# A decoder block on eight cores: entry by quarters, maxima through one-hot matmuls and the stack, written-out orders, another end

## The chip, the cores and the metric

One Trainium2 chip, all 8 of its cores. Every core runs the same program on 8 of the 64 batch elements, with its own copy of the weights; they exchange nothing. The time is device microseconds of the slowest core. TensorE (PE), VectorE (DVE), ScalarE (ACT), GpSimd (POOL) and SyncE (SP, which here only issues DMAs) each run their own list of instructions in order and wait for each other by semaphores.

## The reference, cut to what matters

```python
x = x + attn(layernorm(x))          # 16 heads of 8, RoPE, ALiBi bias, causal mask, softmax; x is (64, 128, 128)
x = x + xattn(layernorm(x), ctx)    # one head, 120 keys, softmax((q K^T + mask) / sqrt(128)), V = ctx, out W^T + b
x = x + moe(layernorm(x))
def moe(x):
    scores = sigmoid(x @ router_w.T)            # 16 experts in 4 groups: the best 2 groups, of these the best 4
    combine = one_hot(topk_idx) * tw            # weights of the picked four, scaled to a sum of 2.5
    y = (silu(x @ gate_w[e]) * (x @ up_w[e])) @ down_w[e]   # for all 16 experts
    return sum_e(combine[:, e] * y[e]) + shared(x)          # and 2 shared ones, unscaled
```

## The kernel before, in words

A core has 8 batch elements of 128 tokens and 128 features, in two chunks of four (`NB = 4`, 512 columns). A written order of steps, `ORDER`, made by `schedule()`, is walked by every compute engine, which does its own part of each step. A step is a name and a number.

*Entry, per chunk.* A0: moments of x on DVE (`moments`), reciprocal root by a power on POOL. N1: normalise on DVE. A1: transposes on PE, copied by ACT to `xn1T`. AQ, AK: projections and rotation (two fp32 matmuls of 512 columns, three DVE instructions). A3, A4: q and k, fp32, are cut into three bf16 parts each (`split`) by ACT copies and subtractions on POOL (q) and DVE (k). AV: the values. SP then copies the parts by 12 DMAs into the chunk's `stacks`, where each head has rows for six products of parts, one group of rows for the position bias, and 64 rows for the causal mask. The mask rows are copied in by ACT, DVE and POOL (`fill`, 16 pieces of 64 x 2048 bf16 for the two chunks).

*Units.* A unit is four heads of one batch element, 32 in all. S: the scores into PSUM, and their maximum per row on DVE (`mx`). POOL multiplies a negated identity by the maxima, a 128 x 512 diagonal product `Dm`. T: PE multiplies `Dm` by ones, which spreads minus the maximum over the columns, and adds the transposed scores; ACT takes the exponential (`PT`). V: values times `PT`. S and T use two banks of PSUM each, in turn (`OTHER`).

*Chain, one per batch element*, after its fourth unit: Uc copy, C1 (transposes, division by the row sums), C2, C3 (output product, x1, moments), N2, C4, C5 (cross scores, mask, maximum and difference in three DVE steps), P2 (exponential), C6, C7 (x2, moments), N3. POOL makes the reciprocal roots and adds the bias.

*Experts, per chunk*, after L3 (transposes, fp32 cut into two fp32r parts) and the router (R, K0 to K3). 18 experts (`EXPERT_ORDER`: one shared, 15 routed, the other shared, the last routed). E: gate and up, three fp32r matmuls each; tanh on ACT; two DVE steps. F: the down product (four fp32 matmuls), scaled per token into `yw` by ACT, added to `x2` by POOL. E and F use second banks once the last unit is done (`SECOND`). W: the weights are cut into two fp32r parts, a copy on ACT and a subtraction on DVE, in six pieces. MK: the key mask, on DVE.

E.0 to E.17 are the first chunk's experts, E.18 to E.35 the second's. A chunk's result leaves by one DMA.

Of the kernel before, what the change touches and what calls it, by code (L numbers as in the profile page):

```python
# [68 lines left out]
LAST_AFTER = (("L3", 6), ("R", 3), ("K0", 1), ("K1", 5), ("K2", 5), ("K3", 5))
TAIL_TICKS = 1  # L70


ENTRY = (("A0 N1 A1", 0), ("A0", 1), ("AQ AK A3 A4 AV", 0), ("N1 A1", 1), ("W", 0))
BEHIND = {0: (("AQ", 1), ("AK", 1)), 1: (("A3", 1), ("AV", 1)), 2: (("A4", 1), ("W", 1)), 3: (("VW", 0), ("MK", 0), ("W", 2)),
          4: (("VW", 1),), 5: (("W", 3),), 7: (("W", 4),), 9: (("W", 5),)}


def schedule():

    order, second = [], []
    for names, c in ENTRY:
        order += [(name, c) for name in names.split()]

    chains, experts = [], []

    def spread(steps, i):
        return [place for name, after in steps for place in [(None, i)] * (after - 1) + [(name, i)]]

    def tick():
        for chain in list(chains):
            step = chain.pop(0)
            if step[0]:
                order.append(step)
                if step[0] == "R":
                    m = step[1]  # L100
                    run = [("E", m * ALL_E)]
                    for i in range(ALL_E):
                        run += [("E", m * ALL_E + i + 1)] if i < ALL_E - 1 else []
                        run.append(("F", m * ALL_E + i))
                    experts.append(run)
            if not chain:
                chains.remove(chain)

    def expert(tail):

        if not experts:
            return
        run = experts[0]
        if run[0][0] == "E":
            order.append(run.pop(0))
            second.append(tail and len(second) % 2)
            tick()
        if run and run[0][0] == "F":
            order.append(run.pop(0))
        if not run:  # L120
            experts.pop(0)

    n = 0
    while n < UNITS + V_LAG or chains or experts:
        tail = n >= UNITS + V_LAG
        if n < UNITS:
            order.append(("S", n))
            order.extend(BEHIND.get(n, ()))
        tick()
        if T_LAG <= n < UNITS + T_LAG:  # L130
            order.append(("T", n - T_LAG))
        tick()
        expert(tail)
        tick()
        if V_LAG <= n < UNITS + V_LAG:
            v = n - V_LAG
            order.append(("V", v))
            if v % UB == UB - 1:
                g = v // UB
                last = g // NB == CHUNKS - 1  # L140
                chain = spread(LAST_CHAIN if last else CHAIN, g)
                if g % NB == NB - 1:
                    chain += spread(LAST_AFTER if last else AFTER, g // NB)
                chains.append(chain)
        tick()
        for _ in range(TAIL_TICKS if tail else 1):
            tick()
        n += 1
    return order, second
# [849 lines left out]
```

## Time and profile before

| | |
|---|---|
| median of 2 runs | 215.32 us (214.8 to 215.84) |
| the profiled execution | 215.26 us, of which the slowest core's span is 213.3 us |
| spans of the 8 cores | 210.6 to 213.3 us, granted clock 0.899 to 0.914 |
| busy: PE, DVE, ACT, POOL | 173.5, 159.4, 114.5, 113.0 us |

The span is that of the program's instructions on one core; the rest is around them. Busy shares are means over stages with different limits, so they are read by stage. A granted clock of 1.00 is TensorE's 2.4 GHz, 0.50 its 1.2 GHz.

### The profile page before, as it was taken

The page shows a single profiled execution, that of the slowest core. Times are in us where ns is not written, and L with a number is a line of the kernel's source. Part 1 is how long each engine was busy: PE and PEld are TensorE (multiplying, and loading weights), DVE is VectorE, ACT ScalarE, POOL GpSimd, SP SyncE. Part 2 cuts the span into 40 slices and gives each one's busy share as a digit, 9 for nine tenths or more (in the row PEclk, how much of TensorE's full clock was granted, in tenths as well). Part 3 has the DMA queues.
Part 4 walks back from the last instruction along what each step waited for, and adds up shares of the span by engine and source line. Part 5 has one row for each costly group of instructions (what it writes and reads, how often), then busy time and mean ns, then how long its engine had stood idle before and what let it go on. Part 6 is the DMA issues. An engine that isn't in the chain of part 4 may idle for free.

```text
span 213.3 us, 3692 instructions; the slowest of 8 cores (210.6 to 213.3 us)
## 1 busy us (share of the span) xinstructions
PE 173.5 (81%) x1247; PEld 131.2 (62%) x1247; DVE 159.4 (75%) x375; ACT 114.5 (54%) x282; POOL 113.0 (53%) x112
## 2 busy tenths in 40 slices
PE   8584029836897999999959979999965999999980
PEld 6342024633465666767647768889745888888870
DVE  4737974969769999997999977985998556556550
ACT  7513802374444655556616557677641467766752
POOL 5182931291856877885252455546341355465472
PEclk9959755997579999999979999999995899999998
DMA  4972559865100000000000000000000100000001
GB/s 75 236 249 78 154 136 259 263 127 132 47 3 0 3 3 0 5 3 0 0 0 3 0 2 5 0 0 0 3 0 0 49 0 3 3 0 0 3 0 49
DMA packets 7698, 10.09 MB, mean 47 GB/s; under 512 B 1584, under 2 KB 6896, under 8 KB 7280
## 3 DMA queue, kind: packets, MB, share of 16 engines
q1 hardware_dynamic: 7680, 9.86, 17.6%
q8 instruction: 10, 0.16, 0.3%
q14 instruction: 8, 0.07, 0.1%
HBM read 6.19 MB, written 0.52 MB: 31 GB/s over the span
## 4 chain that ended last, share of the span: by engine, by line
PE 42%; DVE 33%; issue 12%; ACT 6%; POOL 4%; DMA 1%; POOLq 1%; DVEq 0%
PE pV L910 6%; PE pY L910 5%; DVE stacks L344 5%; DVE mx L646 3%; DVE th L737 3%; PE pX L748 2%; DVE xn1T L743 2%; DVE xn L575 2%; POOL Dm L430 2%; PE pV L834 2%; DVE sd L667 2%; PE pH L897 2%; PE pU L897 1%; PE pU L898 1%; PE pH L898 1%
## 5 line engine op out<-in xcount | busy, mean ns | idle before, releaser
L430 POOL TENSOR_TENSOR Dm<-late_sb,mx 128x512 fp32r<-128x512 f32 x32 | 34.6, 1085 | 33.1 <-DVE mx L646 30.9
L450 POOL TENSOR_TENSOR xw<-kr,xw 128x512 f32<-128x512 f32 x18 | 23.0, 1278 | 27.8 <-ACT kr L548 27.8
L450 POOL TENSOR_TENSOR xw<-qr,xw 128x512 f32<-128x512 f32 x18 | 23.0, 1276 | 19.6 <-ACT qr L548 14.5
L548 ACT ACTIVATE kr<-pV,comb 128x128 f32<-128x128 f32 x64 | 18.3, 368 | 16.7 <-PE pV L910 16.5
L910 PEld LDWEIGHTS pY<-w_d,xn1T 128*128 128x128 f32 x160 | 20.5, 191 | 2.6 <-DVE xn1T L743 1.2
L910 PE MATMUL pV<-w_d,xn1T 128*128 128x128 f32 x128 | 18.1, 286 | 4.7 <-DVE xn1T L743 4.7
L910 PE MATMUL pY<-w_d,xn1T 128*128 128x128 f32 x160 | 21.2, 275 | 0.7 <-DVE xn1T L743 0.7
L496 ACT ACTIVATE PT<-pT 128x512 f32<-128x512 f32 x18 | 10.7, 597 | 20.6 <-PE pT L823 20.5
L548 ACT ACTIVATE qr<-pY,comb 128x128 f32<-128x128 f32 x56 | 16.0, 368 | 10.1 <-PE pY L910 10.1
L910 PEld LDWEIGHTS pV<-w_d,xn1T 128*128 128x128 f32 x128 | 17.2, 199 | 6.6 <-DVE xn1T L743 5.5
L737 DVE SCALAR_TENSOR_TENSOR th<-th,pH 128x512 f32<-128x512 f32 x20 | 13.7, 683 | 8.8 <-ACT th L536 8.8
L737 DVE SCALAR_TENSOR_TENSOR th<-th,pS 128x512 f32<-128x512 f32 x16 | 11.0, 687 | 11.1 <-ACT th L536 11.0
L393 POOL TENSOR_TENSOR rstd<-veps,mhalf 128x1 f32<-128x1 f32 (+1 forms) x18 | 11.2, 624 | 10.5 <-DVE veps L571 10.5
L834 PE MATMUL pV<-PT,Vs 128*9 128x128 f32 x256 | 13.7, 289 | 3.3 <-ACT PT L496 3.2
L743 DVE SCALAR_TENSOR_TENSOR xn1T<-th,pU 128x512 f32<-128x512 f32 x20 | 13.7, 687 | 0.7
L748 PE MATMUL pH<-q_sb,xn 128*128 128x128 f32 x8 | 2.0, 395 | 14.6 <-DVE xn L575 14.6
L536 ACT ACTIVATE th<-pH 128x512 f32<-128x512 f32 x20 | 12.2, 609 | 2.3 <-PE pH L899 2.1
L344 DVE COPY stacks<-mask_sb 64x2048 bf16<-64x2048 bf16 x7 | 10.6, 1555 | 2.8 <-DMA mask_sb<-mask_rows_dram 2.8
L646 DVE TENSOR_REDUCE mx<-pS 128x4 f32<-128x512 f32 x18 | 12.3, 685 | 0.2
L743 DVE SCALAR_TENSOR_TENSOR xn1T<-th,pT 128x512 f32<-128x512 f32 x16 | 11.0, 687 | 0.5
L646 DVE TENSOR_REDUCE mx<-pH 128x4 f32<-128x512 f32 x14 | 9.5, 680 | 2.2 <-PE pH L809 2.2
L536 ACT ACTIVATE th<-pS 128x512 f32<-128x512 f32 x16 | 9.8, 613 | 1.7 <-DVE xn1T L743 1.5
(173 smaller groups left out, 456.3 us busy)
## 6 DMA issues: line engine op xcount, KB each, us to landing
stacks<-split SPq DMA_DIRECT2D x24, 128.0 KB
gate_raw<-gate_dram SPq DMA_DIRECT2D x1, 1152.0 KB, 12.6
up_raw<-up_dram SPq DMA_DIRECT2D x1, 1152.0 KB, 14.3
w_d<-down_dram SPq DMA_DIRECT2D x1, 1152.0 KB, 19.2
xl<-x_dram SPq DMA_DIRECT2D x2, 256.0 KB, 5.8
stacks<-bias_rows_dram SPq DMA_DIRECT2D x2, 256.0 KB
out_dram<-xw SPq DMA_DIRECT2D x2, 256.0 KB, 2.4
ctxs<-ctxT_dram SPq DMA_DIRECT2D x1, 480.0 KB, 10.2
```

Of the source, the lines that this page charges most:

```text
L344: engine_copy(dst, src).then_inc(s.filled[c], 1)
L393: return pool.tensor_tensor(dst, var, mhalf[:, 0:var.shape[1]], ALU.pow)
L430: pool.tensor_tensor(Dm[:, i % 2], nidf.unsqueeze(1).broadcast_to([128, HU, SEQ]), mx[:, i % 2, :].unsqueeze(2).broadcast_to([128, HU, SEQ ...
L450: pool.tensor_tensor(so_far, yw[i % 2], so_far, ALU.add).then_inc(s.acc_ok, 1)
L496: act.activation(PT[:, i % 2, :], T_BANK[OTHER[i]][:, :], ACT.Exp).then_inc(s.p_ok, 1)
L536: act.activation(th[:, i % 2, :], H_BANK[SECOND[i]][:, :], ACT.Tanh, scale=0.5).then_inc(s.th_ok, 1)
L548: last = act.activation(yw[i % 2][:, q, :], bank[:, q * SEQ:(q + 1) * SEQ], ACT.Copy, scale=comb[:, m, q, e:e + 1])
L646: dve.reduce_max(mx[:, i % 2, :], S_BANK[OTHER[i]][:, :].rearrange("p (j k) -> p j k", j=HU), AX.X).then_inc(s.mx_ok, 1)
L737: dve.scalar_tensor_tensor(act_a[:, i % 2, :], th[:, i % 2, :], 1.0, H_BANK[SECOND[i]][:, :], ALU.add, ALU.mult).then_inc(s.a_ok, 1)
L743: dve.scalar_tensor_tensor(gb[:, i % 2, :], act_a[:, i % 2, :], 0.5, U_BANK[SECOND[i]][:, :], ALU.mult, ALU.mult).then_inc(s.g_ok, 1)
L834: last = pe.matmul(pV[j * TILE:j * TILE + VC, u * SEQ:(u + 1) * SEQ], Vs[:, b // NB, b % NB, u * HU + j, :], PT[:, i % 2, j * SEQ:(j + 1) ...
L910: last = pe.matmul(Y_BANK[SECOND[i]][:, q * SEQ:(q + 1) * SEQ], gb[:, i % 2, q * SEQ:(q + 1) * SEQ], w_d[:, e, :], start=True, stop=True)
```

## The change

- The entry goes by quarters of two batch elements (`QB = 2`). The x loads come in four, the first ahead of all; part of the q and k constants is loaded by ACT's queue, `ctx` earlier. Plain and swapped projections share a bank. There are three stack buffers of a quarter each, so the fourth quarter waits for T.7; the mask copies are 12, on ACT and DVE only. Each DMA into a stack now brings the q part and the k part of a product together, six for a quarter.
- The maxima of a batch element (16 heads) are gathered in `mx` twice (POOL copy), transposed at once (step M), and made into a bf16 high and low part by ACT and DVE (`nm`). For the first four batch elements T adds them by a matmul with a one-hot column (`of_head`) per head; for the others ACT issues a DMA (MD) that puts them into two rows of the stack's bias group. The diagonal products, the product with ones and the second S and T banks are gone.
- C5 is one `tensor_tensor_reduce` (sum, scaling, minimum), P2 takes its result as bias; the masks, W's subtraction, the addition of epsilon and the reciprocal of the cross sums move to POOL.
- The four compute engines have orders of their own, written out as tables. In PE's, KW.n stands for n filler matmuls of 256 columns with ones, whose result nobody reads (62 in all, and the 15 of 512 columns at the start as before).
- The second banks of E and F serve the second chunk only, at every second expert.
- The last expert is a shared one. DVE adds it to `x2` from PSUM in two halves, which two DMAs (SP, ACT) take out.

The diff, cut to what the text speaks of:

```diff
...
-PAIRS = [(0, 0), (0, 1), (0, 2), (1, 0), (1, 1), (2, 0)]
+PAIRS = [(0, 0), (0, 1), (1, 0), (1, 1), (0, 2), (2, 0)]
...
-FILLS = 4
+FILLS = 2
...
-EXPERT_ORDER = [EXPERTS, *range(EXPERTS - 1), EXPERTS + 1, EXPERTS - 1]
+EXPERT_ORDER = [EXPERTS, *range(EXPERTS), EXPERTS + 1]
...
+TENSOR_ORDER = steps("""
+    A1.0 KW.3 AK.0 AQ.0 KW.8 A1.1 KW.7 AK.1 AV.0 AQ.1 KW.3 A1.2 VW.0 AV.1 AQ.2 AK.2 A1.3 KW.7 S.0 VW.1 S.1 KW.5 S.2 AQ.3 S.3 AK.3 S.4 M.0 KW.4 S.5 T.0
...
+VECTOR_ORDER = steps("""
+    A0.0 FL.2 N1.0 FL.3 A0.1 FL.6 AK.0 AQ.0 N1.1 A3.0 A0.2 A0.3 A4.0 AK.1 N1.2 N1.3 AQ.1 A3.1 FL.7 FL.10 AQ.2 AK.2 S.0 A4.1 S.1 S.2 A3.2 S.3 S.4 M.0
...
+SECOND = [i >= ALL_E and i % 2 for i in range(CHUNKS * ALL_E)]
...
+            load(0)
+            sp.dma_start(mask_sb[:, :, :], mask_rows).then_inc(s.mask_in, 16)
+            load(1)
...
+            act.dma_start(q_sb[:, 0:FIRST_Q], q_side[:, 0:FIRST_Q]).then_inc(s.qa_in, 16)
+            act.dma_start(k_sb[:, 0:FIRST_K], k_side[:, 0:FIRST_K]).then_inc(s.ka_in, 16)
...
+                if step == "M":
+                    pool.wait_ge(s.mx_ok, (i + 1) * UB)
...
+                    pool.tensor_copy(mx[:, g, HEADS:], mx[:, g, 0:HEADS]).then_inc(s.twice_ok, 1)
...
-                    pool.tensor_tensor(Dm[:, i % 2], nidf.unsqueeze(1).broadcast_to([128, HU, SEQ]),
-                                       mx[:, i % 2, :].unsqueeze(2).broadcast_to([128, HU, SEQ]), ALU.mult).then_inc(s.d_ok, 1)
...
+                    dve.scalar_tensor_tensor(nm[0:2 * HEADS, g, :], high[:, g, :], of_high, max_T(i), ALU.mult, ALU.subtract).then_inc(s.nm_ok, 1)
...
+                    dve.tensor_tensor_reduce(sm[:, g], pX[g][:, 0:KEYS], kmask[:, i, :], -XSCALE, TAKEN, ALU.add, ALU.min, smax[:, one]).then_inc(s.sd_ok, 1)
...
+                if step == "F":
+
+                    dve.wait_ge(s.y_ps, i + 1)
+                    dve.wait_ge(s.acc_ok, i)
+                    for p in range(2):
+                        half_of = x2[:, i // ALL_E * NB + p * QB:i // ALL_E * NB + (p + 1) * QB, :]
+                        y = Y_BANK[SECOND[i]][:, p * QW:(p + 1) * QW].rearrange("p (b d) -> p b d", b=QB)
+                        dve.tensor_tensor(half_of, y, half_of, ALU.add).then_inc(s.last_ok, 1)
...
+                        if b < BY_CHOICE:
+
+                            pe.matmul(cols, of_head[0:ROWS, h:h + 1].broadcast_to([ROWS, SEQ]), nm[0:ROWS, b % 2, :], start=True, stop=False)
...
```

How the instructions stand. First PE at the entry, from the first transposes on, before (L748 is a transpose, L778 and L779 the projections, L784 the values, L809 the scores of a unit):

```order
L748 MATMUL pH<-q_sb,xn 128x128 x4
L778 MATMUL pU<-xn1T,q_sb 128x512
L779 MATMUL pY<-xn1T,q_sb 128x512
L778 MATMUL pX<-xn1T,k_sb 128x512
L779 MATMUL pX<-xn1T,k_sb 128x512
L784 MATMUL pV<-k_sb,xn1T 128x128 x4
L748 MATMUL pH<-q_sb,xn 128x128 x4
L809 MATMUL pS<-stacks 128x128 x4
```

And now, the eleven rows up to and with the first unit's scores (L798 is a filler, L791 a transpose, L838 and L839 the projections, L847 the values, L857 the cross values, L868 the scores):

```order
L798 MATMUL pV<-ones_r 128x256 x3
L791 MATMUL pH<-q_sb,xn 128x128 x2
L857 MATMUL pX<-late_sb,ctxs 120x128 x4
L847 MATMUL pH<-k_sb,xn1T 128x128 x2
L838 MATMUL pU<-xn1T,q_sb 128x256
L839 MATMUL pU<-xn1T,q_sb 128x256
L838 MATMUL pY<-xn1T,k_sb 128x256
L839 MATMUL pY<-xn1T,k_sb 128x256
L791 MATMUL pH<-q_sb,xn 128x128 x2
L798 MATMUL pV<-ones_r 128x256 x7
L868 MATMUL pS<-stacks 128x128 x4
```

The first scores stood behind the second chunk's transposes; they now stand behind the fourth quarter's, and behind the projections of the third.

DVE in the unit stage, before, a stretch with the parts C5, C3 and C6 of chains (L646 is a unit's maximum, L665 to L667 the cross softmax, L571 adds epsilon, L670 the reciprocal of the sum):

```order
L646 TENSOR_REDUCE mx<-pS 128x4
L665 SCALAR_TENSOR_TENSOR sm<-kmask,qmask,pX 128x120
L666 TENSOR_REDUCE smax<-sm 128x1
L667 TENSOR_SCALAR sd<-sm,smax 128x120
L646 TENSOR_REDUCE mx<-pH 128x4
L657 TENSOR_TENSOR x<-pX,xl 128x128
L566 BN_STATS stats<-x 128x6
L569 BN_AGGR mv<-stats 128x2
L571 TENSOR_SCALAR veps<-mv 128x1
L670 RECIPROCAL rsum<-sum 128x1
L646 TENSOR_REDUCE mx<-pS 128x4
```

And now, where C5.2, C5.3 and M.5 stand (L667 is a unit's maximum, L706 the new reduction and the read of its accumulator, L679 the low part of the maxima):

```order
L667 TENSOR_REDUCE mx<-pS 128x4
L706 ISA sm,smax<-pX,kmask 128x120
L706 ISA smax 128x1
L667 TENSOR_REDUCE mx<-pS 128x4
L706 ISA sm,smax<-pX,kmask 128x120
L706 ISA smax 128x1
L679 SCALAR_TENSOR_TENSOR nm<-high,late_sb,pV 32x128
L667 TENSOR_REDUCE mx<-pS 128x4
```

Three instructions have become two, those of epsilon and of the reciprocal have left the engine, and one for M has come in per batch element.

## Rows read from the trace of the kernel before

**Rows 1.** Windows: length, busy us of PE, PEld, DVE, ACT, POOL, clock, DMA share, GB/s

```profile
0.00:31.60 31.60, 15.32 (x39) 9.52 (x40) 20.87 (x41) 13.88 (x12) 16.76 (x17) 0.77 0.59 156
34.10:100.60 66.50, 57.64 (x593) 37.79 (x592) 56.53 (x134) 34.16 (x75) 43.02 (x47) 0.90 0.24 60
...
80.63:87.60 6.97, 6.71 (x86) 4.54 (x82) 6.62 (x21) 4.04 (x11) 5.59 (x8) 1.00 0.01 2
```

**Rows 2.** Timeline of the entry: start, us, engine, operation [idle before]

```profile
5.74 0.87 DVE L566 BATCH_NORM_STATS2 stats<-xl 128x6 f32<-128x128 f32 x4
...
8.45 1.11 DVE L575 TENSOR_SCALAR xn<-xl,mv,rstd 128x128 f32<-128x128 f32 x4 [1.21 <-POOL rstd L393]
...
17.80 8.40 SPq L355 DMA_DIRECT2D stacks<-split  x12
...
22.10 4.65 POOL L344 COPY stacks<-mask_sb 64x2048 bf16<-64x2048 bf16 x2
...
22.62 6.93 DVE L344 COPY stacks<-mask_sb 64x2048 bf16<-64x2048 bf16 x4
...
30.73 1.09 PE L748 MATMUL pH<-q_sb,xn 128*128 128x128 f32 x4 [12.15 <-DVE xn L575]
```

**Rows 3.** Instructions of one line, the mask copies on DVE: duration in ns, min/median/max

```profile
L344 DVE COPY stacks<-mask_sb x7: 676/1739/2371, 2.8 to 28.9; 64x2048 bf16<-64x2048 bf16 x7
```

**Rows 4.** Timeline, two subtractions of the rounding at the same time

```profile
41.29 1.57 DVE L616 TENSOR_TENSOR kr<-kr,split 128x512 f32<-128x512 f32 x1
...
42.27 1.60 POOL L411 TENSOR_TENSOR qr<-qr,split 128x512 f32<-128x512 f32 x1
```

**Rows 5.** Timeline of PE within one round of four units

```profile
75.38 0.41 PE L834 MATMUL pV<-PT,Vs 128*9 128x128 f32 x8
75.71 0.33 PE L748 MATMUL pX<-q_sb,at 128*128 128x128 f32 x1
75.88 0.39 PE L809 MATMUL pH<-stacks 120*128 120x128 bf16 x4
76.08 0.48 PE L820 MATMUL pU<-Dm,ones_r 128*128 128x512 f32 x1
76.40 0.40 PE L823 MATMUL pU<-stacks 120*128 120x128 bf16 x4
76.63 0.44 PE L853 MATMUL pX<-late_sb,atT 128*128 128x128 f32 x2
```

**Rows 6.** Windows, PE alone, around the second router

```profile
158.70:162.30 3.60, 0.05 (x2) 0.70 0.00 0
162.30:166.70 4.40, 4.40 (x14) 0.50 0.00 0
```

**Rows 7.** Groups of DVE by line: busy us, mean ns | idle before

```profile
L646 DVE TENSOR_REDUCE mx<-pS 128x4 f32<-128x512 f32 x18 | 12.3, 685 | 0.2
...
L667 DVE TENSOR_SCALAR sd<-sm,smax 128x120 f32<-128x120 f32 x8 | 4.6, 578 | 0.3
...
L571 DVE TENSOR_SCALAR veps<-mv 128x1 f32<-128x1 f32 (+1 forms) x18 | 2.8, 155 | 0.6
...
L665 DVE SCALAR_TENSOR_TENSOR sm<-kmask,qmask,pX 128x120 f32<-128x120 f32 x8 | 2.7, 333 | 0.3 <-PE pX L859 0.3
...
L666 DVE TENSOR_REDUCE smax<-sm 128x1 f32<-128x120 f32 x8 | 2.2, 278 | 0.3
```

**Rows 8.** Timeline of PE, two down products of the last stage

```profile
170.53 1.05 PE L910 MATMUL pV<-w_d,xn1T 128*128 128x128 f32 x8
...
172.82 1.05 PE L910 MATMUL pY<-w_d,xn1T 128*128 128x128 f32 x8
```

**Rows 9.** Timeline of the last microseconds, after the last down product

```profile
208.05 1.14 ACT L548 ACTIVATE kr<-pV,comb 128x128 f32<-128x128 f32 x4 [1.43 <-PE pV L910]
209.27 1.26 POOL L450 TENSOR_TENSOR xw<-kr,xw 128x512 f32<-128x512 f32 x1 [1.31 <-ACT kr L548]
210.56 0.39 SPq L384 DMA_DIRECT2D out_dram<-xw  x1
```

More of the change, by code:

```diff
@@ L69 @@
[L69 to L149, printed above, removed]
@@ L157, with count @@
+""")
+SECOND = [i >= ALL_E and i % 2 for i in range(CHUNKS * ALL_E)]
+def count(name, order, step):
+    return sum(done == name for done, _ in order[:order.index(step)])
 class Signals:
@@ L381, in _ @@
-            for m in range(CHUNKS):
-                sp.wait_ge(s.acc_ok, (m + 1) * ALL_E)
-                sp.dma_start(out_c[m], x2[:, m * NB:(m + 1) * NB, :]).then_inc(s.out_ok, 16)
-            sp.wait_ge(s.out_ok, 16 * CHUNKS)
+            stack(2)
+            sp.dma_start(up_raw[:, :, :], up).then_inc(s.up_in, 16)
+            stack(3)
+            sp.dma_start(w_d[:, :, :], down).then_inc(s.down_in, 16)
+            sp.wait_ge(s.acc_ok, ALL_E)
+            sp.dma_start(out_c[0], x2[:, 0:NB, :]).then_inc(s.out_ok, 16)
@@ new lines, in _ @@
+                if step in ("A3", "B3") and h >= 2:
+                    act.wait_ge(s.stack_in[h - 2], STACKED[h - 2])
+                if step == "A3":
+                    act.wait_ge(s.rq_ok, h + 1)
+                    copy(parts(h, 0, 0), qr[:, half(h)], s.q0_ok)
+                if step == "B3":
+                    act.wait_ge(s.rk_ok, h + 1)
+                    copy(parts(h, 1, 0), kr[:, half(h)], s.k0_ok)
+                if step == "A4":
+                    act.wait_ge(s.qrest_ok, h + 1)
+                    copy(parts(h, 0, 1), qr[:, half(h)], s.q1_ok)
@@ L608, in _ @@
+                    dve.wait_ge(ready, h + 1)
+                    if h == 0:
+                        dve.wait_ge((s.qb_in, s.kb_in)[k], 16)
+                    if h >= 2:
+                        dve.wait_ge((s.q2_ok, s.k2_ok)[k], h - 1)
+                    three = [t.rearrange("p (b t) -> p b t", b=QB) for t in (r[:, half(h)], rope_b[:, :], bank[:, 0:QW], bank[:, QW:2 * QW])]
                     dve.tensor_tensor(three[0], three[2], by_batch(cos), ALU.mult)
-                    if c + k > 0:
-                        dve.wait_ge(s.rope_ok, 2 * c + k)
+                    for name, done in (("AQ", s.rq_ok), ("AK", s.rk_ok)):
+                        if count(name, VECTOR_ORDER, (step, i)):
+                            dve.wait_ge(done, count(name, VECTOR_ORDER, (step, i)))
@@ L757, in _ @@
+            warm(pV, WARM, W)
+            roped = False
+            for nth, (step, i) in enumerate(TENSOR_ORDER):
+                if step == "KW":
+                    if TENSOR_ORDER.index(("V", 0)) > nth:
+                        warm(pV, i, QW)
+                    else:
+                        if not roped:
+                            pe.wait_ge(s.rq_ok, QUARTERS)
+                            roped = True
+                        warm(pU, i, QW)
+                    continue
                 c, g = i, i % 2
@@ new lines, in _ @@
+                    if h > 0:
+                        pe.wait_ge((s.rq_ok, s.rk_ok)[int(step == "AK")], h)
+                    pe.matmul(bank[:, 0:QW], plain, xn1T[:, h // 2, half(h)], start=True, stop=True)
+                    pe.matmul(bank[:, QW:2 * QW], swapped, xn1T[:, h // 2, half(h)], start=True, stop=True).then_inc(done, 1)
+                if step == "AV":
+                    pe.wait_ge(s.xT_ok, min(h + 2, QUARTERS))
+                    if h > 0:
+                        pe.wait_ge(s.v_ok, h)
+                    if h == 0:
+                        pe.wait_ge(s.kb_in, 16)
+                    for q in range(QB):
+                        last = pe.matmul(pH[:, q * SEQ:(q + 1) * SEQ], xn1T[:, h // 2, h % 2 * QW + q * SEQ:h % 2 * QW + (q + 1) * SEQ], w_v, start=True, stop=True)
```

557 lines of the change are left out of this document (315 added, 242 removed).

## The prediction, made before the changed kernel ran

> **What bounds the kernel now.** I read the stages first, then the entry, then one steady round, then the end. The windows [rows 1] show TensorE busy for 15.3 of the first 31.6 us. From the first attention unit to the first expert (34.1 to 100.6) nothing is free: PE 57.6 and DVE 56.5 of 66.5 us. One full round there, four units and one batch element's chain, takes 6.97 us with PE busy 6.71 and DVE 6.62: both are the bound at once. The experts are PE's: 2.29 us from one to the next in the timeline [rows 8].
>
> The entry is a queue of halves. DVE starts statistics at 5.74, but the second chunk's normalisation stands behind four mask copies (22.62 to 29.5), and PE waits for it 12.15 us with the first unit queued behind [rows 2]. A mask copy costs DVE 0.68 us at best and 1.74 in the median [rows 3]; the four here ran beside two GpSimd copies of 2.3. A subtraction of 512 columns took DVE 1.57 us, and GpSimd 1.60 for one that overlaps it [rows 4]; a maximum over 512 columns of PSUM takes 0.69 [rows 7]. After each long PE gap TensorE ran at half clock (1.2 GHz): 162.3 to 166.7, behind a 3.6 us gap [rows 6].
>
> **The change: the entry.** Everything now comes in quarters of two batch elements, so each step costs half and the first unit needs a quarter's matrices, not a chunk's. DVE's work ahead of the first maximum: statistics of eight blocks 2.7 us (0.87 per four, and the aggregates), normalisation 2.2 (1.11 per four) [rows 2], rotation for three quarters, 18 instructions of 256 columns at half of that 0.69, 6.2, three subtractions 1.2, five mask copies at 0.68, 3.4 [rows 3]: 15.7 us. x now goes first and is half as long; I let it land at 4.5 against 5.7. 20.2 us, and 2.1 for waits that I see in the order (DVE must wait for GpSimd's power before N1.0, and for PE's AQ.2 and AK.2 before S.0): the first maximum at 22.3 against 34.1. If all five copies run at the median of 1.74, and the subtractions at twice their price, it is 29. PE's own queue gives the same: A1.3 stands behind AQ.2, which waits for the rotation of quarter 1; S.0 at about 21.7. The stack is not late: six DMAs at the 0.70 us of the twelve (8.40) [rows 2], issued from about 12.6 on (x at 4.5; then DVE's two statistics, a normalisation, three copies and two rotations, 6.5, a wait for the power, and ScalarE's copy), are out by 17. GpSimd keeps no mask copy at all.
>
> ScalarE now issues two of the first loads. It saves SP's issue time only if the DMA engines have room. The Trainium skill, "DMA: Bandwidth & Descriptors", section "Issuing engines are not separate DMA queues", says that both queues run on the same sixteen engines; by that the loads land no sooner for it, and my 4.5 would go up towards the 5.7 of the row, 1.2 us in the sum.
>
> **The units, up to the first expert.** DVE: a round was 6.62 us [rows 1], of which four maxima are 2.74 (0.685 each), so the chain is 3.88. It loses the three softmax steps (0.33, 0.28, 0.58) for one instruction over the same 120 columns plus a read of its accumulator; no row shows either, so by the nearest [rows 7], 0.33 and 0.15, with bounds of 0.3 and 1.2 for the two. It loses two epsilon additions (0.155 each) and a reciprocal of one column (the same size, 0.15). The chain is 2.71. Up to L3.0 DVE then has 31 maxima (21.2), four chains (10.8), the start of a fifth (0.55), seven new M steps (0.28 each by the nearest row of 128 columns [rows 7]: 2.0), the last quarter's rotation (2.1), five subtractions (0.4, or 0.8 beside GpSimd: 2.5), a copy (0.7), L3 (0.8): 40.7 us. The weights' subtractions and the key masks have gone to GpSimd. With DVE busy 85% of the stage, as in the row of before, that is 47.9 us against 66.5. From 22.3: L3.0 ends at 70.2, and E.0 starts a microsecond later, **71.2 against 100.6**. At 95%, which the steady round reached, it is 66; at 75% 77.
>
> PE does not forbid it. By start to start [rows 5] a unit is S 0.20, the diagonal product 0.32, T 0.23, V 0.33. The first 16 units put four one-hot matmuls of T's kind in place of the diagonal product, 0.23 for 0.32; the others pay nothing, as their maxima come by DMA into the stack. M adds a transpose, at most 0.17 (the step C2, 75.71 to 75.88), eight times. Up to E.0 that is 31 S (6.2), 22 T (8.7), 20 V (6.6), four chains at 2.35, which is the round's 6.71 less four units at 1.09 (9.4), and 6.4 for M, the last quarter's projections, VW, L3 and R: 37.3 us, and 34 filler matmuls of 256 columns at 0.12 (half of the 0.23 of 512 fp32r columns, six of which and 0.89 for the down product make the 2.29 of [rows 8]) 4.1 more: 41.4 of 48.9. The fillers stand where PE waits anyway; if that cover is gone, they cost 4.1. The scores now have one bank: S, maximum (0.69), S makes at least 1.2 us a unit, 37 for 31, under 47.9. T has one bank too, shared in turn by PE's 0.46 and one exponential over 512 columns; if that is no longer than the maximum, 1.3 us a unit. M.4 to T.16 goes over GpSimd, PE, ScalarE, DVE and a DMA of some 2.5 us; S.20 to S.26 stand in between.
>
> **From E.0 to the last down product.** 36 experts at 2.29 are 82.6 us [rows 8]; ten T 2.3, twelve V and one S 4.3, 3.9 chains at 2.35 9.2, router and M 1.4: 99.8. The same sum for before is 94.9, and the stage took 107.4 (100.6 to 208.0 [rows 9]): it lost 12.5, of which 3.6 in the router's gap and 2.2 at half clock behind it [rows 6]. There E.17's product waited on DVE behind the routing step; now K2.1 comes after E.18, and PE has E.18 to E.20 ahead of it. Against that, the 18 first experts have one bank each, where before had two from the sixth on. One Y bank needs 0.89 and four scaled copies (1.14 [rows 9], more with handoffs), some 2.6 us; PE has 3.3 of work for each of these experts. I take losses of 7: the router's 5.8 saved, the rest kept. 71.2 and 106.8: the last down product ends at 178.0. Losses of 3 or of 16 are my ends.
>
> **The end.** Four scaled copies, an addition of 1.26 on GpSimd, the DMA's issue at 210.56 [rows 9]: 5.3 us from the last product to the end. Now the shared expert is last, added by DVE from PSUM in two halves (0.39 each by half of 0.69 and a bit), but only after the 16th routed expert, just ahead of it, has been scaled and added. That one ends 0.9 earlier, so the scaling (1.5) and addition (1.3) end 2.0 after the last product; halves and DMA: 4.0 to the end instead of 5.3. It ends at 182.0; the profiled execution had 2.0 us around its span (215.26 against 213.3), and stands 0.1 under the median. **184.0 us**, about 31 under before.
>
> **Rivals.** (1) *The port takes it back.* GpSimd gets six weight subtractions of 768 columns (some 1.9 us each, by the last addition's 1.26 for 512 [rows 9]), eight masks, eps and power pairs on the chains. For it: [rows 3, 4]. Against: GpSimd loses 32 diagonal products, and DVE's maxima read PSUM. If the twelve or so meetings each cost 0.9 (1.57 less 0.69), that is 11 us: 195. The Trainium skill, "SBUF — State Buffer", section "SBUF: two separate sides", has the shared pair as a lock held for a whole instruction; the pair of rows agrees with it, and by it a meeting with a weight subtraction could cost all of 1.9. (2) *The orders fit better than the old ones*: DVE at 95%, losses of 3: 66 and 102.8 and 4 and 2: 175 to 178. (3) *Single banks bind*: each of the 18 first experts waits half a microsecond more, ScalarE having a tanh, the scaled copies and the units' exponentials in turn: 9 us, 193. For it: the 2.6 above leaves 0.7. Against: in before two banks helped a stage that still lost 12.5. (4) *Slower*: TensorE at half clock through the whole unit stage, since PE idles in it more often than before. 41.4 us of work become 83, E.0 at 105, and with the clock falling at each experts' gap as well the sum is 218 to 222. It decides when over 90% of the stage is at half clock; the row of before granted 0.90 on average [rows 1]. At half of it PE's 62 us exceed 48.9 by 13: 197. (5) *The entry's gain is hidden*: the experts wait for weights. Loads are issued after the stacks, but up_raw by about 33, and before's longest landed 20 us after issue; E.0 is at 71. I leave it out.
>
> **How the numbers follow.** The forecast has 0.55 (180 to 190), rival 2 0.15, rivals 1 and 3 and half of a slow clock together 0.23, the slower case 0.03, and 0.04 for a gain within what cannot be told. Leaving out the worst and the best gives 176 to 199. A measurement of this kernel tells about 2% from no change: faster by over 2% 0.93, within 0.04, slower 0.03.
>
> **What would show it.** The first maximum at 21 to 25 us; E.0 at 66 to 77; DVE busy near 41 us in between, with mask copies near 0.7; PE clock 1.00 for most of it; E.0 to the last product 103 to 110 without a 3.6 us gap at the router; 4 us at the end. I am wrong if DVE idles more than a fifth of the unit stage, if an engine that I did not sum turns out the bound (ScalarE gets six mask copies and four DMA issues more), or if the fillers do not hold the clock.

## The result, and the profile of the changed kernel

The changed kernel took **185.05 us** (median of 9 runs, 184.39 to 185.84) beside 215.4 us for the kernel before (8 runs, 214.8 to 215.84): a ratio of 0.859, 95% interval 0.857 to 0.861. The forecast was 184.0 in a range of 176 to 199. The profiled execution took 184.75 us; its slowest core is core 5 with a span of 182.7 us (forecast 182), the eight lie between 181.6 and 182.7. Medians and ratios, here and below, leave out the executions in which the cores of one die ran over 1% longer than the others at a lower clock.

The windows of the changed kernel, cut at its own events: the first maximum, E.0, the router of the second chunk and what follows it (columns as in [rows 1]):

```profile
0.00:22.98 22.98, 18.51 (x103) 15.55 (x103) 16.05 (x52) 14.01 (x20) 11.18 (x26) 1.00 0.59 144
22.98:72.37 49.39, 44.57 (x559) 33.35 (x558) 43.04 (x102) 33.73 (x77) 32.63 (x52) 1.00 0.42 121
72.37:131.80 59.43, 56.67 (x446) 46.04 (x447) 43.60 (x124) 40.14 (x119) 31.27 (x42) 1.00 0.01 2
131.80:147.50 15.70, 13.62 (x72) 11.51 (x72) 13.24 (x48) 7.12 (x19) 5.19 (x5) 0.89 0.06 17
147.50:177.00 29.50, 29.45 (x182) 25.95 (x180) 16.28 (x25) 21.09 (x66) 16.97 (x14) 1.00 0.00 1
```

Against [rows 1] the entry is 11.1 us shorter (34.1 to 22.98) and the stage up to E.0 17.1 us shorter (66.5 to 49.39). DVE's work in that stage fell from 56.5 to 43.0 us, and its busy share stayed where it was, 85 and 87%. The granted clock is 1.00 up to the router.

The entry. In the timeline of PE the first S stands at 21.74, where the forecast had 21.7, and TensorE has fillers (L798, of ones_r) where it had a 12.15 us wait [rows 2]:

```profile
20.69 0.38 PE L791 MATMUL pH<-q_sb,xn 128*128 128x128 f32 x2
20.82 1.07 PE L798 MATMUL pV<-ones_r 128*128 128x256 f32 x7
21.74 0.40 PE L868 MATMUL pS<-stacks 120*128 120x128 bf16 x4
```

The mask copies on DVE (one line, durations in ns, min/median/max) now have the good end of [rows 3] as their median:

```profile
L331 DVE COPY stacks<-mask_sb x6: 652/678/1151, 5.6 to 34.9; 64x2048 bf16<-64x2048 bf16 x6
```

The unit stage. DVE and GpSimd share a port to the memory SBUF, and it is not free there. The three meetings of a DVE instruction with a weight subtraction of GpSimd, in the timelines of DVE and then of GpSimd:

```profile
37.73 0.41 DVE L652 TENSOR_TENSOR rope_b<-pY,k_sb 128x256 f32<-128x256 f32 x1
38.18 1.62 DVE L653 TENSOR_TENSOR kr<-kr,rope_b 128x256 f32<-128x256 f32 x1
50.09 1.91 DVE L660 TENSOR_TENSOR split<-kr,split 128x256 bf16<-128x256 f32 x1
67.15 1.96 DVE L615 TENSOR_SCALAR x<-xw,mv,rstd 128x128 f32<-128x128 f32 x1 [0.15 <-POOL rstd L398]
```
```profile
37.70 1.81 POOL L450 TENSOR_TENSOR gate_l<-gate_raw,gate_h 128x768 fp32r<-128x768 f32 x1
48.14 3.58 POOL L450 TENSOR_TENSOR gate_l<-gate_raw,gate_h 128x768 fp32r<-128x768 f32 x2
67.22 3.58 POOL L450 TENSOR_TENSOR up_l<-up_raw,up_h 128x768 fp32r<-128x768 f32 x2
```

L653 takes 0.43 us when nothing is beside it; here it ends at 39.80, just 0.29 after GpSimd's instruction ends at 39.51. L660 takes 0.41; here it ends at 52.00, 0.28 after the pair of subtractions. L652, ahead of L653, reads one operand from PSUM, starts inside the first subtraction and takes its normal 0.41. The third meeting, L615, has one tensor operand, from SBUF; it takes 1.96 for 0.34 and ends 0.1 behind the first of its two subtractions. The three are 4.3 us over their normal times.

The router. On TensorE the gap before the shared-bank product is 1.84 us instead of about 3.6 [rows 6], and the 3.4 us behind it run at half clock on this core (0.63 us for a matmul that takes 0.39):

```profile
136.67 1.05 PE L994 MATMUL pY<-w_d,xn1T 128*128 128x128 f32 x8
139.57 1.37 PE L994 MATMUL pV<-w_d,xn1T 128*128 128x128 f32 x8 [1.84 <-DVE xn1T L777]
140.59 0.77 PE L981 MATMUL pS<-x3h,gate_l 128*128 128x512 f32 x1
141.16 0.63 PE L982 MATMUL pS<-x3l,gate_h 128*128 128x512 f32 x1
```

The gap is as long on the other cores, but on cores 1, 2 and 3 the clock behind it stayed at 1.00 (140 to 148); on cores 0, 4, 5, 6 and 7 it was 0.79 to 0.83 there.

The end, all engines, beside [rows 9]. The last product ends at 179.5; no scaled copy and no addition of 1.27 us stand behind it, only DVE's two halves and two DMAs; 3.2 us to the end:

```profile
178.21 1.27 POOL L474 TENSOR_TENSOR xw<-qr,xw 128x512 f32<-128x512 f32 x1 [0.23 <-ACT qr L583]
178.36 1.16 PE L994 MATMUL pV<-w_d,xn1T 128*128 128x128 f32 x8 [1.40 <-DVE xn1T L777]
179.58 0.76 DVE L786 TENSOR_TENSOR xw<-pV,xw 128x256 f32<-128x256 f32 x2 [1.28 <-PE pV L994]
180.03 0.39 SPq L381 DMA_DIRECT2D out_dram<-xw  x1
180.37 0.40 ACTq L589 DMA_DIRECT2D out_dram<-xw  x1
```

### The profile page after: what moved, and what is told of

It is laid out like the page before. It is cut to its first block, busy times and chain, and to the rows that moved or that the text cites. A ratio compares the mean times of both kernels' runs of the same rounds, so it can differ in the third digit from the quotient of the medians.

```text
span 182.5 us, 3978 instructions; the slowest of 8 cores (181.6 to 182.7 us)
## 1 busy us (share of the span) xinstructions
PE 165.4 (91%) x1365; PEld 134.5 (74%) x1365; DVE 134.2 (74%) x351; ACT 117.1 (64%) x302; POOL 99.5 (55%) x138
## 4 chain that ended last, share of the span: by engine, by line
PE 62%; DVE 17%; issue 8%; POOL 6%; ACT 5%; DVEq 0%; POOLq 0%; ACTq 0%
PE pY L994 12%; PE pV L994 4%; PE pV L911 4%; PE pV L798 4%; DVE mx L667 3%; PE pH L981 3%; PE pS L868 3%; PE pT L897 3%; PE pX L791 3%; PE pH L983 3%; PE pH L982 3%; PE pU L983 2%; PE pU L981 2%; PE pU L982 2%; POOL xw L474 2%
## 5 line engine op out<-in xcount | busy, mean ns | idle before, releaser
L667 DVE TENSOR_REDUCE mx<-pS 128x4 f32<-128x512 f32 x32 | 21.9, 684 | 4.2 <-PE pS L868 4.1
L527 ACT ACTIVATE PT<-pT 128x512 f32<-128x512 f32 x32 | 19.1, 596 | 8.7 <-PE pT L897 6.8
L897 PE MATMUL pT<-stacks 120*128 120x128 bf16 x128 | 15.1, 219 | 0.7 <-ACT PT L527 0.6
L398 POOL TENSOR_TENSOR rstd<-mv,mhalf 128x1 f32<-128x1 f32 (+1 forms) x20 | 12.2, 612 | 6.2 <-DVE mv L610 4.7
L868 PE MATMUL pS<-stacks 120*128 120x128 bf16 x128 | 12.6, 221 | 1.9 <-DVE mx L667 1.7
L798 PE MATMUL pV<-ones_r 128*128 128x256 f32 (+1 forms) x52 | 12.8, 394 | 1.0 <-POOL mone L388 1.0
L487 ACT ACTIVATE stacks<-mask_sb 64x2048 bf16<-64x2048 bf16 x6 | 11.4, 1899 | 2.3 <-DMA mask_sb<-mask_rows_dram 2.3
L981 PE MATMUL pH<-x3h,gate_l 128*128 128x512 f32 x27 | 12.8, 472 | 0.1
L897 PEld LDWEIGHTS pT<-stacks 120*128 120x128 bf16 x128 | 10.6, 98 | 2.1 <-issue 1.7
L868 PEld LDWEIGHTS pS<-stacks 120*128 120x128 bf16 x128 | 7.8, 98 | 5.9 <-DVE mx L667 4.3
L583 ACT ACTIVATE kr<-pY,comb 128x128 f32<-128x128 f32 x32 | 9.1, 371 | 4.6 <-PE pY L994 4.5
```

The costliest lines, as they stand in the source:

```text
L527: act.activation(PT[:, i % 2, :], pT[:, :], ACT.Exp).then_inc(s.p_ok, 1)
L583: last = act.activation(yw[i % 2][:, q, :], bank[:, q * SEQ:(q + 1) * SEQ], ACT.Copy, scale=comb[:, m, q, e:e + 1])
L667: dve.reduce_max(mx[:, b % 2, u * HU:(u + 1) * HU], pS[:, :].rearrange("p (j k) -> p j k", j=HU), AX.X).then_inc(s.mx_ok, 1)
L798: pe.matmul(bank[:, 0:cols].rearrange("p (j k) -> p j k", k=128), ones_r[:, :], ones_r[:, :].unsqueeze(1).broadcast_to([128, cols // 128, ...
L868: last = pe.matmul(pS[:, j * SEQ:(j + 1) * SEQ], Qs[b // QB][0:ROWS, h, seq], Ks[b // QB][0:ROWS, h, seq], start=True, stop=True)
L897: last = pe.matmul(cols, Ks[b // QB][0:ROWS, h, seq], Qs[b // QB][0:ROWS, h, seq], start=b >= BY_CHOICE, stop=True)
```

## The experiments

The experiments ran on other chips than the result. Chips differ: on two of them the kernel before had medians of 216.7 to 217.3, and the changed kernel, run again on one, 186.1 (185.39 to 187.18), at the same ratio of 0.859. So I read ratios where there are some, and otherwise the events in the traces, above all when E.0 starts. E.0 is given for cores 0, 2, 4 and 6 of each trace; in the changed kernel it starts there at 71.8 to 72.6, mean 72.1. On the third chip (fillers and weight subtractions) the kernel before scattered from 219.1 to 225.4, so it gives no ratio.

### Fillers

```
- A1.0 KW.3 AK.0 AQ.0 KW.8 A1.1 KW.7 AK.1 ...
+ A1.0 AK.0 AQ.0 A1.1 AK.1 ...          (all KW steps out)
```

> The changed kernel without its 62 filler matmuls (28 in the entry, 34 after S.0); the 15 warming ones ahead of the entry stay. The forecast says that they stand where PE waits anyway, so taking them out frees nothing. Theory A (they hold the clock): stretches of the first 72 us fall to the lower level of 1.2 GHz; if about 14 us of work run at half clock, as many as the kernel before had in its slow stretches, the time is 3 to 7 us longer, 188 to 192. Theory B (PE has enough work without them, the clock stays): 184 to 185, within 1 us. Theory C (they cost the 4.1 us that the forecast priced): 181.

187.75 us (187.73 to 188.05), against 184.82 for the kernel with the weight subtractions on DVE on the same chip, whose E.0 stands where the changed kernel's does. Windows of its slowest core:

```profile
5.00:12.00 7.00, 3.50 (x16) 2.26 (x15) 5.93 (x18) 4.28 (x5) 3.94 (x8) 1.00 0.76 192
12.00:17.00 5.00, 3.92 (x14) 3.20 (x15) 3.76 (x17) 3.64 (x6) 3.28 (x7) 0.71 0.42 112
22.00:26.00 4.00, 1.73 (x12) 1.32 (x11) 3.10 (x7) 4.00 (x5) 3.82 (x6) 0.79 0.47 115
60.00:72.00 12.00, 9.51 (x90) 6.85 (x86) 9.11 (x24) 6.01 (x15) 8.18 (x16) 0.72 0.01 4
```

The clock (the third number from the end) falls in the entry and again from 60 on, each time after TensorE idled. The first maximum comes at 22.9 on this core, but at 23.5 in the mean of all eight, for 22.8 in the changed kernel. E.0 is at 72.9 to 75.7, mean 74.0, 1.9 later. Theory A, at its lower end.

```
- A1.3 KW.7 S.0 VW.1 S.1 KW.5 S.2 AQ.3 S.3 AK.3 S.4 M.0 KW.4 S.5 ...
+ A1.3 KW.7 S.0 VW.1 S.1 S.2 AQ.3 S.3 AK.3 S.4 M.0 S.5 ...      (KW out behind S.0 only)
```

> The changed kernel without the 34 filler matmuls after S.0 only; those of the entry stay. If the clock is lost in the entry, where PE idles most, this kernel keeps 1.00 in the unit stage and takes 184.5 to 185.5, and the difference to the kernel without any fillers is the entry's. If those after S.0 carry it, it is as slow as that one, 188 or more. If they cost time by standing in PE's way, it is 181 to 184.

187.13 us (186.76 to 187.18), E.0 at 72.9 to 73.8. The clock held until 60 and was 0.78 in 60 to 72 and 0.61 in 72 to 78 on the slowest core. Against the 184.82, the fillers behind S.0 carry 2.3 us of the slowest core's time and those of the entry 0.6, what lies between the two kernels. In the mean span of the eight cores it is 1.3 and 0.7 (182.0, 183.3 and 184.05). As the last version below does without the 18 ahead of S.22 at no cost, it should be the 16 between S.22 and E.0 that count; no run takes out those alone.

### The port: weight subtractions on DVE, and in pieces

```
- POOL_ORDER: ... M.2 W.0 XW.0 ... W.1 W.2 ... W.3 ... M.6 W.4 W.5 F.0
+ VECTOR_ORDER: ... S.12 W.0 ... S.19 W.1 ... S.20 W.2 ... S.26 W.3 ... S.28 W.4 ... S.29 W.5
```

> The changed kernel with the six weight subtractions W.0 to W.5 back on DVE, as in the kernel before, and all else as it is. Theory A (they were moved for their length: DVE is the bound of the unit stage): 6 instructions of 768 columns, 0.8 us each if nothing else is on the port, are 5 us more work on DVE, from which come off the three meetings seen in the trace (L653 at 1.62, L660 at 1.91, L615 at 1.96 us, some 4.3 us over their normal times). DVE was busy 87% of the stage, so E.0 comes between 0 and 3 us later and the time is 185 to 188. Theory B (the meetings are the dearer of the two): E.0 1 to 2 us earlier, 183 to 184. Theory C (DVE's idle time hides both): 185, no change. The DVE queue is full behind S.12, so I take 187.

184.82 us (184.41 to 184.91); E.0 at 71.7 to 72.2. The group on DVE shows the price, 0.95 us each where GpSimd needs 1.81:

```profile
L717 DVE TENSOR_TENSOR gate_l<-gate_raw,gate_h 128x768 fp32r<-128x768 f32 x3 | 2.8, 949 | 0.0
L717 DVE TENSOR_TENSOR up_l<-up_raw,up_h 128x768 fp32r<-128x768 f32 x3 | 2.8, 947 | 0.0
```

In the kernel before, beside GpSimd's diagonal products, they took DVE 1.31 to 1.40 each. 5.7 us more work on DVE, 4.3 us of meetings gone, and E.0 at the same place: the move of the weights to GpSimd, as it was made, was worth nothing. My 187 was wrong.

```
- pool.tensor_tensor(lo[:, third(i), :], raw[...], hi[...], ALU.subtract).then_inc(s.low_ok, 1)
+ for p in range(3):
+     two = slice(first + 2 * p, first + 2 * p + 2)
+     last = pool.tensor_tensor(lo[:, two, :], raw[:, two, :], hi[:, two, :]..., ALU.subtract)
+ last.then_inc(s.low_ok, 1)
```

> The changed kernel with each weight subtraction on GpSimd cut into three of 256 columns, in the same place of its queue. Theory A (the port is held by one instruction until it ends): DVE can get in between the pieces, and the meetings shrink from 1.6 to 2.0 us to at most a third of a weight subtraction, 0.6, over the normal time: E.0 1 to 3 us earlier, 182 to 184. Theory B (the two alternate on the port, and both are simply slowed): the pieces change nothing but GpSimd's fixed costs, 185 to 186, and DVE's instructions beside them stay at 1.6 or more.

**182.20 us** (181.96 to 182.92), E.0 at 69.5 to 70.0. The same L660 (here L664) in the same place, beside the same subtractions in six pieces, which now take 0.7 each:

```profile
49.19 0.42 DVE L664 TENSOR_TENSOR split<-kr,split 128x256 bf16<-128x256 f32 x1
```
```profile
47.23 4.34 POOL L453 TENSOR_TENSOR gate_l<-gate_raw,gate_h 128x256 fp32r<-128x256 f32 x6
```

1.91 became 0.42, and the other two meetings fell from 1.62 to 0.53 and from 1.96 to 0.88. GpSimd pays 0.8 us more for the six pieces and TensorE gets E.0 2.3 us earlier. Theory B would have left them at 1.6 or more. DVE waits for the end of a piece where it waited for the end of a whole subtraction.

### Undoing single parts

```
- EXPERT_ORDER = [EXPERTS, *range(EXPERTS), EXPERTS + 1]
+ EXPERT_ORDER = [EXPERTS, *range(EXPERTS - 1), EXPERTS + 1, EXPERTS - 1]
  (F.35 on ScalarE and GpSimd again, one output DMA on SP)
```

> The changed kernel with the old end: routed expert 15 is again the last, its product scaled by ScalarE and added by GpSimd, one DMA for the half of the output; the shared expert stands just ahead of it. Theory A (the end is worth what its rows say): last product to the end 5.3 us as before the change in place of 3.2, 187.2. Theory B (the copy from PSUM in halves only moves work, since the 16th expert's addition ends last either way): under 1 us, 185.5. All else, E.0 and the last product's end at 179.5 included, stays.

187.1 us (186.74 to 188.34), ratio 0.862 (0.859 to 0.865), which does not separate from 0.859. The trace does. Its last product stands at 178.24, and behind it:

```profile
179.43 1.14 ACT L583 ACTIVATE kr<-pV,comb 128x128 f32<-128x128 f32 x4 [1.96 <-PE pV L992]
180.65 1.26 POOL L474 TENSOR_TENSOR xw<-kr,xw 128x512 f32<-128x512 f32 x1 [1.38 <-ACT kr L583]
181.94 0.39 SPq L381 DMA_DIRECT2D out_dram<-xw  x1
```

5.2 us from the product's end (179.4) to the span's (184.6), 2.0 more than the 3.2 of the changed kernel; the mean span of its cores is 184.2 against 182.3. So the events show theory A's 2 us, and the total does not tell them from noise.

```
- BY_CHOICE = 4
+ BY_CHOICE = 8        (and MD.4 to MD.7 out of ScalarE's order)
```

> The changed kernel with one-hot matmuls for all 32 units (BY_CHOICE 8) and no maxima sent into the stacks by DMA. TensorE gets 4 more matmuls in each of 16 units, 0.23 us a unit by start to start, 3.7 in all: 2.3 for the ten units behind E.0, where it is never idle, and 1.4 for the six ahead of it. Theory A (the DMA path for the later half saves TensorE's time and its latency is covered): 2.3 to 3.7 longer, 187.3 to 188.8; I take 187.8. Theory B (the wait for the DMA ahead of T.16 costs more than the matmuls): E.0 comes earlier by a microsecond or more and the time is 184 to 186.

188.14 us (187.43 to 188.58), ratio 0.866 (0.863 to 0.868), against 0.859: about 1.4 us. E.0 at 72.1 to 72.4: the 1.4 us ahead of it are hidden. From E.0 to the last matmul of the last product it is 109.3 us on core 5 (72.5 to 181.8), against 106.8 on the changed kernel's core 5 (72.4 to 179.2): 2.5, where ten units at 0.23 make 2.3. Theory A in sign and place; in the time less than its 2.3 to 3.7. The path by DMA for the later half is the better one.

```
- dve.tensor_tensor_reduce(sm[:, g], pX[g][:, 0:KEYS], kmask[:, i, :], -XSCALE, TAKEN, ...)
+ add, reduce_max, subtract as before; exp with scale=XSCALE
```

> The changed kernel with the softmax step of the chain back in three DVE instructions (mask addition, maximum, subtraction: 0.33, 0.28 and 0.58 us in the kernel before) in place of the fused one and its accumulator read (0.28 and 0.08): 0.83 us more DVE work in each of eight chains, of which four stand ahead of E.0. Theory A (DVE bounds the unit stage): 3.3 us more work at 87% busy, and the chain longer by as much each time: E.0 2.5 to 4 us later, 187.5 to 189. Theory B (the orders leave slack at these places): under 1.5 us, 185 to 186.5. Behind E.0 both expect nothing.

188.91 us (187.95 to 189.65), ratio 0.871 (0.868 to 0.874): 1.3% above the changed kernel. The groups of DVE ahead of E.0, where 0.28 + 0.08 stood:

```profile
L706 DVE TENSOR_TENSOR sm<-pX,kmask 128x120 f32<-128x120 f32 x4 | 1.1, 278 | 0.4 <-PE pX L941 0.4
L707 DVE TENSOR_REDUCE smax<-sm 128x1 f32<-128x120 f32 x4 | 1.1, 278 | 0.1
L708 DVE TENSOR_SCALAR sd<-sm,smax 128x120 f32<-128x120 f32 x4 | 2.1, 532 | 0.1
```

0.73 us more per chain, 2.9 for four. E.0 at 73.2 to 75.4, mean 73.9, 1.8 later: between my two theories. The rest of the difference lies behind E.0, where I expected none and cannot explain it; on the slowest core 1.3 us of it is a stretch of clock 0.96 after 147.

### The entry and the clock, in the kernel before

```
- ENTRY = (("A0 N1 A1", 0), ("A0", 1), ("AQ AK A3 A4 AV", 0), ("N1 A1", 1), ("W", 0))
+ ENTRY = (("A0 N1 A1", 0), ("A0", 1), ("AQ AK", 0), ("N1 A1", 1), ("A3 A4 AV", 0))     (W.0 behind S.0)
```

> The kernel before, in halves as it was, with one thing changed in the order of its entry: the second chunk's normalisation and transposition (N1.1, A1.1) stand ahead of the mask copies and transposed weights (A3, A4, AV), and W.0 is moved behind S.0. Theory A (half of the entry's gain is a matter of the order on DVE, not of quarters): the 12.15 us wait of TensorE for the normalisation shrinks by the four copies' 7 us, the first maximum at 29 to 31 instead of 34.1 and the time 3 to 5 us shorter than before. Theory B (the copies have to be done ahead of the first unit in any order): under 1.5 us of gain. The forecast has quarters as the cause, with 11.8 us in all.

223.73 us, ratio **1.030** (1.027 to 1.032): slower than before, which neither theory had. The first maximum came at 39.6 on the slowest core. ScalarE and TensorE, from their timelines:

```profile
21.95 0.60 ACT L455 ACTIVATE xn1T<-pH 128x512 f32<-128x512 f32 x1 [10.42 <-PE pH L748]
22.44 0.62 ACT L455 ACTIVATE split<-qr 128x512 bf16<-128x512 f32 x1
```
```profile
38.92 0.61 PE L809 MATMUL pS<-stacks 120*128 120x128 bf16 x4 [15.30 <-DMA stacks<-split]
```

The rotated q and k were there at 17.4 and 19.6, but ScalarE's split stood behind its copy of the second chunk's transposition, which waits 10.42 us for DVE's normalisation through TensorE. With halves, the second chunk's step either waits behind the first's masks (before) or holds up the first's stacks (here).

```
+ WARM 15 -> 21; 50 fillers ahead of A1.1, 12 ahead of V.0, 7 ahead of S.6
```

> The kernel before with filler matmuls alone added: 21 in place of 15 warming ones at the start, 50 of 256 columns ahead of A1.1 (in its 12 us wait), 12 ahead of V.0 and 7 ahead of S.6; nothing else of the change. In its profile stretches of 6.8, 13.65, 3.4, 6.8, 3.4 and 6.8 us ran at half clock on one core. Theory A (the clock held is part of the 30 us gained; the forecast named no share for it in the first 100 us): the granted clock of the first 60 us goes to 1.00, and the time falls by 4 to 8 us, 208 to 211. Theory B (at half clock TensorE only loses what it would wait anyway, because DVE's mask copies and maxima bound these stages): less than 2 us, 213.5 to 215.5.

214.73 us in one run, beside 216.71 (215.84 to 217.32): 2.0 less, or 0.9%, with no interval. Windows of 20 to 30 and 40 to 60 on the slowest core, of this kernel and then of the kernel before:

```profile
20.00:30.00 10.00, 8.56 (x38) 6.76 (x36) 9.29 (x10) 4.99 (x5) 7.46 (x4) 1.00 0.59 167
40.00:60.00 20.00, 17.08 (x150) 11.49 (x148) 15.91 (x26) 10.29 (x19) 13.66 (x11) 0.91 0.37 98
```
```profile
20.00:30.00 10.00, 0.00 (x0) 0.00 (x0) 8.87 (x9) 5.63 (x6) 7.40 (x4) 0.68 0.55 158
40.00:60.00 20.00, 13.37 (x115) 8.66 (x114) 16.20 (x26) 10.22 (x17) 12.80 (x10) 0.77 0.48 117
```

The clock rose from 0.77 to 0.91 there, not to 1.00, and the first maximum and E.0 came 1.0 and 2.3 us earlier on the slowest cores (1.4 and 3.5 in the mean of eight). Theory B's time, at its edge: as far as these fillers bring the clock back, it is worth about 2 us of the 30.

### GpSimd's old products as ballast

```
  pool.tensor_copy(mx[:, g, HEADS:], mx[:, g, 0:HEADS]).then_inc(s.twice_ok, 1)
+ if i < BY_CHOICE:
+     for q in range(UB): pool.tensor_tensor(Dm[:, q], idf..., len_f..., ALU.mult)   (128 x 512 each)
```

> The changed kernel with half of GpSimd's old work put back as ballast: 16 products of 512 columns like the old diagonal ones (1.04 us each in the kernel before), four behind each of M.0 to M.3, into a buffer that nobody reads; all else as it is, and nothing is left out. It tells what the one-hot matmuls are worth that took this work off GpSimd. GpSimd was busy 32.6 of the 49.4 us between the first maximum and E.0; with 16.6 more it has 49.2. Theory A (the change rests on GpSimd being free, for its queue now holds the masks, the weights' subtractions and the chains' powers, and DVE waits on its port): E.0 comes 5 to 12 us later, at 77 to 84, and DVE's instructions on SBUF beside these products show 1 us more each; 190 to 197. Theory B (GpSimd's idle time takes nearly all of it, as it does not bound the stage): E.0 at 73 to 74, 186 to 187.

192.37 us (191.96 to 192.79), ratio 0.887 (0.885 to 0.889), 6 us by the ratio; E.0 at 78.9 to 79.7, 7.2 later. Three waits (total us, times, longest), which in the changed kernel come to 0.2, under 0.2 and 4.1 us:

```profile
DVE xn L622 <- POOL rstd L399: 3.5, 3, 2.0
PE pX L888 <- POOL mx L446: 3.4, 2, 2.3
DVE mx L674 <- PE pS L875: 8.2, 13, 2.4
```

Theory A. DVE's own work is no longer for it (41.4 us from 22.9 to 78.0, against 43.0 in the whole stage): meetings cost it little, and its queue stands still behind steps that wait for GpSimd. Half of the old products put E.0 back by 7 us; that the one-hot matmuls took them off GpSimd is what makes room there for the rest. The trace also narrows what a meeting is: VectorE's statistics (L611), which read SBUF alone, took their normal 0.29 us at 44.08 and 53.02, inside products of GpSimd.

### A version that is faster than both

```
  weight subtractions in three pieces; W.1 ahead of M.3; the 18 fillers between S.1 and S.22 out
- E.20 F.18
+ E.20 KX.14 F.18          (14 fillers into a bank that is free then)
```

> What the runs point to, in one kernel made from the changed one: weight subtractions on GpSimd in three pieces of 256 columns (E.0 came at 69.9 by that alone, in place of 72.4); the 18 fillers between S.1 and S.22 taken out, where TensorE showed no idle time (18 x 0.12 = 2.1 us, of which I count half); W.1 put in GpSimd's idle time ahead of M.3; and 14 fillers into a free bank ahead of F.18, in the 1.84 us gap behind the router, behind which TensorE ran at half clock for 3.4 us (1.7 us of loss). If the gap's fillers hold the clock: E.0 at 68 to 69.5, E.0 to the last product 105.5, 179 us. If the clock falls anyway behind the gap: 180.5. If the fillers between S.1 and S.22 were needed: half clock for some stretch of 35 to 60 us, E.0 at 71 or later, 182 to 184.

> The changed kernel, unaltered, as the run that the one of this call is compared with on the same chip: a ratio of 0.859 to the kernel before, as measured.

I expected 179. It took **182.62 us** (182.04 to 183.18), ratio to before 0.842 (0.838 to 0.845), beside 186.1 and 0.859 (0.855 to 0.864) for the changed kernel on the same chip: about 2% less, or 2.3 us in the mean span of the eight cores (180.0 for 182.3), where the pieces alone had 179.7. E.0 is at 69.9 to 70.2, no earlier than with the pieces alone: taking out the middle fillers and moving W.1 gained nothing together, and the clock did not need those fillers (1.00 from 22.7 to 70 on the slowest core). At the router, TensorE:

```profile
134.52 1.84 PE L802 MATMUL pX<-ones_r 128*128 128x256 f32 x14
136.20 1.05 PE L1002 MATMUL pY<-w_d,xn1T 128*128 128x128 f32 x8
137.43 1.16 PE L1002 MATMUL pV<-w_d,xn1T 128*128 128x128 f32 x8 [0.18 <-DVE xn1T L781]
138.34 0.48 PE L989 MATMUL pS<-x3h,gate_l 128*128 128x512 f32 x1
```

The fillers fill the gap and the clock holds, now on all eight cores (1.00 in 138 to 148): the matmuls behind it take 0.39, not 0.63. On the slowest core that gain is gone again later: TensorE idles 1.0 us in 141 to 145, which it did not do there before, since DVE's next routing step is as long as ever, and the clock was 0.94 and 0.89 in 155 to 165. From E.0 to the last gate product in pH it is 98.7 us there, as with the gap (98.8), and 98.1 on cores 0 and 2 (98.8 and 98.0).

## Why the prediction was right

**The entry: right**, 22.98 for 22.3 and the first S at 21.74 for 21.7. x was in at 4.75 (forecast 4.5; 5.7 before), the six stack DMAs were issued from 12.5 to 16.9 (12.6 to 17). That splitting the loads over two issuing engines might give nothing was not borne out here, though x is also half as long, so the run does not separate the two. The mask copies ran at 0.68 in the median, but one at 1.15, and the rotation's pieces take 0.41 to 0.43 where I halved 0.69 to 0.345: a term of 6.2 that measures 7.5. The order experiment shows a mutual wait of two halves, which does not arise with quarters. How the 11.1 us divide between quarters, the mask copies taken off GpSimd and the earlier loads is not shown: no run undoes one of them.

**The unit stage: right in its time, with DVE's work under-sized.** Forecast 47.9 us to the end of L3.0 with 40.7 of DVE work, and 48.9 to E.0; measured 49.4 to E.0 with 43.0. Under-sized: the rotation (0.07 each), M (0.33 for 0.28), and 4.3 us of port meetings for which the sum had 0.4. Over-sized: C5, 0.36 for 0.48 in each of four chains. These make over 4 us, and the work was only 2.3 more; which other term gave back the rest I have not found. E.0 at 72.4 for 71.2. The step behind the choice held: DVE was busy 87% (85 assumed), and PE's 44.6 of 49.4 us did not forbid it.

**The port (rival 1): the mechanism is real, its count was not.** Twelve meetings at 0.9 were to cost 11 us. There were three, at 1.2 to 1.6 each, and one of 0.3 beside a short addition. Two of the three have both tensor operands in SBUF, and L615 its only one; instructions with an operand in PSUM were not held up, DVE's 31 maxima among them (0.685 whatever GpSimd did), nor were the statistics. In [rows 4] DVE's 1.57 us also has more behind it than the row beside it: a diagonal product of GpSimd ran from 41.27 to 42.31. The page of the Trainium skill weighed in the prediction, "SBUF — State Buffer", section "SBUF: two separate sides", has the pair as locked for a whole instruction, on VectorE's side by one with two SBUF inputs or in a two-port mode. The runs agree: L653 and L660, with two, ended 0.29 and 0.28 us behind GpSimd's instruction, and with pieces of a third L660 took 0.42. In which mode L615 ran no run shows.

**Fillers: right that they hold the clock and stand where TensorE waits.** Without them the time goes up by 2 to 3 us, and taking out the 18 in the middle gained nothing, so they cost nothing either. Rival 4, half clock through the whole stage, had no sign: without any filler the clock of the stage's windows was between 0.72 and 1.00.

**E.0 to the last product: right, 107.1 for 106.8.** I had losses of 7 with all 5.8 of the router saved. The router's gap went from 3.6 to 1.84 us and its slow stretch from 4.4 to 3.4, so 3.5 of the 5.8 are left; the rest of the stage lost 3.8, not the 6.7 that I kept. The total of this stage is right because these two misses cancel, which is luck. Rival 3, single banks, did not come: in 72.37 to 131.80 TensorE was busy 56.67 of 59.43 us.

**The end: 3.2 for 4.0.** I had the 16th expert's addition end 2.0 us behind the last product. The shared expert's product ends not 0.9 but 2.6 us behind the 16th's (it waits for DVE, 1.40), so that addition ends with the product (179.48 and 179.5) and only the halves are left. This 0.8 us saved makes up for about half of what the entry (0.7), the unit stage (0.5) and the experts (0.3) took more.

**Where the 30 us come from**, by events: 11.1 in the entry, 17.1 up to E.0, 0.3 up to the last product, 2.1 in the end. Of the stage's 17.1, DVE's work fell by 13.5, and half of GpSimd's old products put back cost 7. The shares of the single edits were not all measured, and of the entry's 11.1 none: the fused C5 is worth 1.8 us ahead of E.0, the fillers 1.9, the weights' move nothing.

## What to carry to other kernels

Count the meetings of two engines that share a port by where their operands lie, not by how many instructions each has; and if a long one on the slack engine is met, cut it in pieces before you move it: three pieces were worth 2.3 us, moving it back to DVE nothing. An engine off the critical path that is two thirds busy is not free: its queue holds small steps that others wait for. And an order that looks wasteful in the entry may be one side of a mutual wait: the one other order tried here cost 3%, and with smaller pieces the wait does not arise.
